# Splitting seven tables into high and low parts: VectorE reads the high part from PSUM instead of SBUF

## The chip, the cores and the metric

One Trainium2 chip, one of its cores. The metric is the device time of one execution in microseconds (us); lower is better. The core has five engines with queues of their own: TensorE (PE in the profile), VectorE (DVE), ScalarE (ACT), GpSimd (POOL) and SyncE (SP). An engine works through its own queue in order, and engines wait for one another on semaphores.

## The reference

A DLRM tower on 2,048 samples in fp32. Each sample has a dense vector of 128 and 26 ids, each id a row of its own table (128 wide).

```python
e = stack([tbl_0[ids[:, 0]], ..., tbl_25[ids[:, 25]]], axis=1)
combined = concatenate([dense[:, None, :], e], axis=1)          # 27 vectors of 128
interactions = einsum('bnd,bmd->bnm', combined, combined)
z = concatenate([dense, interactions[:, TRIU_I, TRIU_J]], axis=1)   # 351 pairs
h = concatenate([z, dense], axis=1)
h = maximum(h @ W_top1 + b_top1, 0); h = maximum(h @ W_top2 + b_top2, 0)
y = h @ W_top3
```

## The kernel before

**Tiling.** The samples go in 16 steps j of 128 samples; two steps are one unit u of 256. Rows reach the chip in two ways.

**Cold tables (16).** GpSimd issues one indirect DMA for each table and step (`gather`, line 322) into `rows`. TensorE turns them four at a time (`transposes`, line 358; called T0 to T3), and ScalarE takes them into `feats` (`take_turned`). `rows` has two buffers, so the gathers of step j wait for the turns of step j-2. In steps 0 and 1 a fifth batch of three gathers (`EXTRA`, T4) stands in for three hot tables. So the gathers of step 0 are numbers 1 to 19, those of step 1 are 20 to 38, those of step 2 are 39 to 54. The gathers have the GpSimd queue to themselves until the last steps.

**Hot tables (10, of 1,000 rows).** They lie in SBUF whole, and a lookup is a matmul with a one-hot matrix. [...] ScalarE writes the high part (`split`, line 558), VectorE subtracts it from the raw table (`split`, line 509). VectorE also makes the one-hot matrices (`make_onehot`, line 525), two for each lookup, by comparing `hot_ids` in SBUF with `numbers`, a row of row numbers in PSUM. A lookup (`lookup`, lines 370 and 372) is 16 matmuls, 8 chunks times high and low. On VectorE the head is written as a loop, `for t in range(NHOT): make_onehot(t); split(t)`, so two one-hots and one subtract take turns. Tables 0 to 6 (`EARLY = 7`) are needed in the first step; tables 7 to 9 are split later in the same loop.

**Products and layers.** TensorE forms the products of the 27 vectors of each sample in `quads` (PSUM, two banks, line 389; G pieces), which ScalarE and VectorE copy to `gram` (lines 622 and 500). They go through DRAM and come back as `z`, for three layers (H). VectorE zeroes `quads` at the start (`quads_clear`), and the first products are formed after lookup 6 of unit 0.

**Order.** The order on TensorE and ScalarE is written out by hand, a string of letters for each step. For step 0 it is

```python
FIRST = "S0 S1 S2 L0 T0 S3 L1 S4 L2 T1 S5 L3 S6 T2 L4 S7 T3 L5 S8 D L6 S9 T4".split()
```

S is a split (on ScalarE), L a lookup, T a turn (on TensorE; ScalarE takes each result), D places the dense vectors. Step 1 has lookups 0 to 4 of unit 1 between G pieces of step 0, then T0, T1, L4, T2. Step 2 begins with T3 and T4 of step 1, has lookups 5 to 9, T0 to T2, and M, VectorE's sum of two parts of W1 (line 550). Step 3 begins with T3 of step 2. A lookup of unit 0 waits for its table's `hot_ready`, which line 509 raises. SyncE loads `hot_ids` of the next unit after the one-hots of this one are made (line 237), and W1 and W2 after all ten subtracts.

Of the kernel before, what the change touches and what calls it, by code (L numbers as in the profile page):

```python
# [5 lines left out]
F32 = mybir.dt.float32  # L6
# [4 lines left out]
ACT = mybir.ActivationFunctionType  # L11
# [10 lines left out]
EARLY = 7  # L22
# [70 lines left out]
def dlrm(nc, dense_by_dim, ids, ids_by_unit, tables, W1, W2, smalls, out):  # L93
# [7 lines left out]
    TP = tables[HOT[0]].shape[0] // NCH  # L101
# [17 lines left out]
    with ExitStack() as ctx:  # L119
        def sb(name, shape, dt=F32):  # L120
            return ctx.enter_context(nc.sbuf_tensor(name, shape, dt))

        def ps(name, shape, dt=F32):
            return ctx.enter_context(nc.psum_tensor(name, shape, dt))

        def sem(name):
            return ctx.enter_context(nc.semaphore(name))
# [8 lines left out]
        hot_hi = sb("hot_hi", [P, NHOT, NCH, D], F32R)  # L136
        hot_lo = sb("hot_lo", [P, NHOT, NCH, D], F32R)
# [16 lines left out]
        quads = ps("quads", [P, GB, GQ, TILE])  # L154
        numbers = ps("numbers", [P, 2 * UNIT])

        last_gram = [gram[:, :, :].rearrange("p c s -> p (c s)")[:, a * NF * RUN:(a + 1) * NF * RUN].rearrange(
            "p (c s) -> p c s", s=RUN) for a in range(2)]
        last_z = [z[:, (NU - 1) % 2, :, :, :].rearrange("p c r s -> p (c r s)")[:, a * ZCH * SUB:(a + 1) * ZCH * SUB].rearrange(
# [6 lines left out]
        quads_clear, ones_ready = sem("quads_clear"), sem("ones_ready")  # L166
        w_loaded, w1_merged = sem("w_loaded"), sem("w1_merged")
        staged = [sem(f"staged{t}") for t in range(NHOT)]
        hi_ready, hot_ready = sem("hi_ready"), sem("hot_ready")
        first_ids_loaded, ids_loaded = sem("first_ids_loaded"), sem("ids_loaded")  # L170
        first_hot_ids_loaded = sem("first_hot_ids_loaded")
        hot_ids_loaded = [sem("hot_ids_loaded0"), sem("hot_ids_loaded1")]
# [17 lines left out]
        def raw(t):  # L190

            if t < EARLY - 1:
                flat, at = feats[0:TP, 2:4, :, :].rearrange("p a s f -> p (a s f)"), t
            elif t == EARLY - 1:
                flat, at = h1[0:TP, :, :].rearrange("p c n -> p (c n)"), 0
            elif t < NHOT - 1:
                flat, at = w1[0:TP, :, :].rearrange("p c n -> p (c n)"), t - EARLY
            else:
                flat, at = w2[0:TP, :, :].rearrange("p c n -> p (c n)"), 0
            return flat[:, at * NCH * D:(at + 1) * NCH * D]  # L200
# [290 lines left out]
        def take_products(eng, copy, j, b):  # L491
            u, a = j // 2, j % 2
            eng.wait_ge(quads_ready, GB * j + b + 1)

            if u > 0 and a == 0:
                eng.wait_ge(gram_stored, 32 * u)
            into = last_gram[a][:, :, b * GQ:(b + 1) * GQ]
            if u < NU - 1:
                into = gram[:, :, a * RUN + b * GQ:a * RUN + (b + 1) * GQ]
            copy(into, quads[:, b, :, 0:NF].rearrange("p g c -> p c g")).then_inc(quads_taken[b], 1)  # L500

        @block.vector
        def _(dve):
            nc.vector.memset(quads[:, :, :, :].rearrange("p b g c -> p (b g c)"), 0.0).then_inc(quads_clear, 1)
            nc.vector.memset(ones[:, :], 1.0).then_inc(ones_ready, 1)

            def split(t):
                dve.wait_ge(hi_ready, t + 1)
                nc.vector.tensor_tensor(hot_lo[0:TP, t, :, :].rearrange("p c d -> p (c d)"), raw(t),  # L509
                                        hot_hi[0:TP, t, :, :].rearrange("p c d -> p (c d)").bitcast(F32),  # L510
                                        ALU.subtract).then_inc(hot_ready, 1)

            def make_onehot(m):
                _, u, t = lookups[m]
                if u == 0 and t < FIRST_IDS:
                    dve.wait_ge(first_hot_ids_loaded, 16)
                else:
                    dve.wait_ge(hot_ids_loaded[t >= PARTS[1][0]], 16 * (u + 1))
                for c2 in range(2):

                    if m > 1 and c2 == 0:
                        dve.wait_ge(onehot_used, m - 1)
                    elif m > 1:
                        dve.wait_ge(sum_ready, sum_no[lookups[m - 2]] + 1)
                    nc.vector.tensor_tensor(  # L525
                        onehot[0:TP, (2 * m + c2) % OB, :, :],
                        hot_ids[0:TP, t, :].unsqueeze(1).to_broadcast([TP, HC, UNIT]),
                        numbers[0:TP, c2 * HC:(c2 + 1) * HC].unsqueeze(2).to_broadcast([TP, HC, UNIT]),
                        ALU.is_equal).then_inc(onehot_ready, 1)

            def weigh(u):
                dve.wait_ge(sum_taken, sum_no["H", u, O1 + O2 - 1] + 1)
                nc.vector.tensor_scalar(weighed[:, :], h2[:, 0, :], w3[:, 0:1], None, ALU.mult  # L533
                                        ).then_inc(weighed_part, 1)
                dve.wait_ge(weighed_part, u + 1)
                nc.vector.scalar_tensor_tensor(weighed[:, :], h2[:, 1, :], w3[:, 1:2], weighed[:, :],  # L536
                                               ALU.mult, ALU.add).then_inc(weighed_ready, 1)

            dve.wait_ge(numbers_ready, 1)
            for t in range(NHOT):  # L540
                make_onehot(t)
                split(t)
            for kind, at, k in work:
                if kind == "L" and NHOT <= lookup_no["L", at, k] + 2 < len(lookups):
                    make_onehot(lookup_no["L", at, k] + 2)
                elif kind == "G" and k == 2 * GS - 1:
                    take_products(dve, nc.vector.tensor_copy, at, 1)
                elif kind == "M":
                    dve.wait_ge(w_loaded, 16 * 5)
                    nc.vector.tensor_tensor(w1[:, 0, :], w1[:, 0, :], w1_tail, ALU.add).then_inc(w1_merged, 1)  # L550
                elif kind == "W":
                    weigh(at)

        @block.scalar
        def _(act):
            def split(t):
                act.wait_ge(staged[t], 32)
                nc.scalar.activation(hot_hi[0:TP, t, :, :].rearrange("p c d -> p (c d)"), raw(t), ACT.Copy
                                     ).then_inc(hi_ready, 1)

            def take_turned(j, k):
                n, first, count = turned_no[j, k], k * PB, PB
# [49 lines left out]
            for kind, at, k in work:  # L612
                if kind == "S":
                    split(k)
                elif kind == "T":
                    take_turned(at, k)
                elif kind == "D":
                    place_dense(at)
                elif kind == "L":
                    take_lookup(at, k)  # L620
                elif kind == "G" and k == GS - 1:
                    take_products(act, lambda o, i: nc.scalar.activation(o, i, ACT.Copy), at, 0)  # L622
                elif kind == "G" and k == 2 * GS - 1 and at == NS - 1:
                    act.wait_ge(quads_taken[0], NS)
                    act.wait_ge(quads_taken[1], NS)
                    store_products(act, last_scratch[1], last_gram[1], last_stored)
                elif kind == "H":
                    if at == 0 and k == 0:
                        act.wait_ge(w_loaded, 16 * 5)
                        act.wait_ge(w1_merged, 1)  # L630
                    take_layer(at, k)
# [46 lines left out]
```

## Time and profile before

| what | value |
|---|---|
| median of 3 runs | 382.11 us (381.33 to 384.54) |
| the profiled execution | 382.19 us, of which the span of the trace is 380.3 us |
| mean granted TensorE clock | 0.982 of full speed |
| busy share of the span | PE 89%, POOL 69%, DVE 55%, ACT 47% |
| gathers | 262, one every 1.25 us |

The span runs from the first to the last instruction of the trace; 1.9 us of the execution lie around it. Positions below are microseconds from the start of the span. An idle time stands in brackets with what ended it.

### The profile page before, as it was taken

Reading aid. Unit: us, or ns where it says so; the run is one execution under the profiler, and the core shown is the slowest. Engines: PE = TensorE matmul, PEld = TensorE weight load, DVE = VectorE, ACT = ScalarE, POOL = GpSimd, SP = SyncE. Lnnn points to the kernel's source line nnn. Section 1 sums busy time; section 2 is a strip of 40 time slices with the busy share of each in tenths; the row PEclk is TensorE's granted clock in tenths of the full one; section 3 lists DMA queues with packets and bytes.
Section 4 is the critical chain, followed back from the end, with each engine's and each line's share of the span. In section 5 each row is a group of like instructions: output and inputs, shape, how many; then the busy total and the mean of one; then the engine's idle time right before and its main releaser. Section 6 shows DMA issues by size and latency. Waiting matters only on the chain.

```text
span 380.3 us, 13326 instructions
## 1 busy us (share of the span) xinstructions
PE 336.8 (89%) x6058; PEld 308.0 (81%) x6058; DVE 208.1 (55%) x197; ACT 177.8 (47%) x251; POOL 264.0 (69%) x281
## 2 busy tenths in 40 slices
PE   0675998969999999989999999989999899976897
PEld 0664977958998899978898899978999899965796
DVE  2995993835476663846475663846466563500000
ACT  3463653543546354552545454462545455365132
POOL 6888877777777777777777777777777777740330
PEclk9996998989999999999999999999999999999999
DMA  7999182356225362256225362256325342252210
GB/s 208 255 268 293 44 302 62 101 161 184 85 69 189 92 192 71 87 179 198 69 71 188 93 198 66 69 194 176 99 64 195 83 132 71 63 183 96 74 36 3
DMA packets 30791, 50.05 MB, mean 132 GB/s; under 512 B 18387, under 2 KB 20463, under 8 KB 30736
## 3 DMA queue, kind: packets, MB, share of 16 engines
q1 hardware_dynamic: 21372, 30.16, 25.2%
q0 software_dynamic: 8768, 17.37, 17.4%
q10 hardware_dynamic: 596, 1.68, 1.5%
q8 instruction: 48, 0.79, 0.8%
q14 instruction: 7, 0.06, 0.1%
HBM read 38.68 MB, written 10.49 MB: 129 GB/s over the span
## 4 chain that ended last, share of the span: by engine, by line
PE 74%; POOL 15%; issue 6%; DVE 1%; ACT 1%; DMA 1%
PE sums L370 17%; POOL rows L322 15%; PE sums L372 15%; PE quads L389 12%; PE sums L409 10%; PE sums L420 7%; PE turned L358 6%; PE sums L400 4%; PE sums L435 1%; ACT h L600 1%; DVE weighed L536 1%; DMA rows<-table,all_ids 1%; DVE weighed L533 1%; PE sums L482 1%; DMA all_ids<-ids 0%
## 5 line engine op out<-in xcount | busy, mean ns | idle before, releaser
L322 POOL DMA_INDIRECT rows<-table,all_ids x262 | 256.1, 978 | 80.8 <-issue 78.0
L525 DVE TENSOR_TENSOR onehot<-hot_ids,numbers 125x1024 fp32r<-125x1024 int32 x154 | 181.3, 1218 | 108.3 <-PE sums L372 85.2
L370 PE MATMUL sums<-onehot,hot_hi 125*128 125x256 f32 x616 | 162.9, 301 | 13.9 <-DVE hot_lo L509 13.8
L372 PE MATMUL sums<-onehot,hot_lo 125*128 125x256 f32 x616 | 155.1, 288 | 0.1
L370 PEld LDWEIGHTS sums<-onehot,hot_hi 125*128 125x128 f32 x616 | 120.8, 196 | 15.9 <-issue 12.4
L372 PEld LDWEIGHTS sums<-onehot,hot_lo 125*128 125x128 f32 x616 | 120.7, 196 | 0.3 <-issue 0.3
L583 ACT ACTIVATE feats<-sums 128x256 f32<-128x256 f32 x77 | 53.1, 690 | 101.2 <-PE sums L372 94.1
L566 ACT ACTIVATE feats<-turned 128x512 f32<-128x512 f32 (+1 forms) x66 | 79.1, 1206 | 25.5 <-PE turned L358 25.5
L389 PE MATMUL quads<-feats 128*27 128x27 f32 x4096 | 56.4, 192 | 5.7 <-issue 3.4
L389 PEld LDWEIGHTS quads<-feats 128*27 128x27 f32 x4096 | 45.7, 104 | 18.8 <-issue 6.1
L358 PE MATMUL turned<-ident,rows 128*128 128x128 f32 x262 | 41.5, 282 | 14.2 <-DMA rows<-table,all_ids 12.5
L358 PEld LDWEIGHTS turned<-ident,rows 128*128 128x128 f32 x262 | 30.9, 144 | 18.5 <-DMA rows<-table,all_ids 13.8
L409 PE MATMUL sums<-z,w 117*128 117x256 f32 (+1 forms) x192 | 44.2, 365 | 0.0
L409 PEld LDWEIGHTS sums<-z,w 117*128 117x128 f32 x192 | 34.8, 189 | 4.5
L592 ACT ACTIVATE h<-sums,small 128x256 f32<-128x256 f32 (+1 forms) x32 | 14.8, 461 | 29.1 <-PE sums L409 29.1
L420 PE MATMUL sums<-h,w 128*128 128x256 f32 (+1 forms) x128 | 27.4, 367 | 0.0
L420 PEld LDWEIGHTS sums<-h,w 128*128 128x128 f32 x128 | 22.7, 190 | 2.6
L219 POOL DMA_DIRECT2D z<-last_scratch x12 | 7.1, 608 | 21.0 <-DMA last_scratch<-gram 20.9
L500 DVE COPY gram<-quads 128x432 f32<-128x432 f32 x16 | 9.6, 603 | 21.1 <-PE quads L389 21.1
L400 PE MATMUL sums<-dense_t,w 128*128 128x256 f32 (+1 forms) x64 | 18.5, 370 | 0.0
L533 DVE TENSOR_SCALAR weighed<-h,small 128x256 f32<-128x256 f32 x7 | 2.7, 387 | 27.9 <-ACT h L600 27.9
L622 ACT ACTIVATE gram<-quads 128x432 f32<-128x432 f32 x16 | 8.6, 536 | 11.8 <-PE quads L389 11.8
(44 smaller groups left out, 81.6 us busy)
## 6 DMA issues: line engine op xcount, KB each, us to landing
hot_ids<-ids_by_unit SPq DMA_DIRECT2D x15, 640.0 KB, 5.7
gram_scratch<-gram SPq DMA_DIRECT2D x7, 864.0 KB, 3.7
rows<-table,all_ids POOLq DMA_INDIRECT x262, 4.8
gram_scratch<-gram SPq DMA_DIRECT2D x7, 416.0 KB, 4.5
z<-gram_scratch SPq DMA_DIRECT2D x84, 29.2 KB
feats<-table SPq DMA_DIRECT2D x4, 448.0 KB
w<-table SPq DMA_DIRECT2D x3, 448.0 KB
dense_t<-dense_by_dim SPq DMA_DIRECT2D x8, 128.0 KB, 2.4
```

The lines of the kernel that those rows point to most:

```text
L322: nc.gpsimd.indirect_dma_start(out=rows[:, j % 2, f, :], out_offset=None, in_=tables[t], in_offset=bass.IndirectOffsetOnAxis(ap=all_ids[:, ...
L358: last = nc.tensor.transpose(turned[:, n % 2, i, :], rows[:, j % 2, f, :], ident[:, :])
L370: nc.tensor.matmul(sums[:, n % SB, 0:UNIT], hot_hi[0:TP, t, chunk, :], pick, start=(chunk == 0), stop=False)
L372: last = nc.tensor.matmul(sums[:, n % SB, 0:UNIT], hot_lo[0:TP, t, chunk, :], pick, start=False, stop=(chunk == NCH - 1))
L389: last = nc.tensor.matmul(quads[run * TILE:run * TILE + NF, b, i, 0:NF], one, one, start=True, stop=True)
L400: nc.tensor.matmul(into, w1[:, 0, units], dense_now[:, 0:SUB] if last_unit else dense_now, start=True, stop=False)
L409: last = nc.tensor.matmul(into, w1[0:ZP, 1 + c, units], z_now[0:ZP, c, :, :], start=False, stop=(c == ZCH - 1))
L420: last = nc.tensor.matmul(sums[:, n % SB, 0:width], w2[:, c, units], h1[:, c, 0:width], start=(c == 0), stop=(c == O1 - 1))
L525: nc.vector.tensor_tensor(onehot[0:TP, (2 * m + c2) % OB, :, :], hot_ids[0:TP, t, :].unsqueeze(1).to_broadcast([TP, HC, UNIT]), numbers[0: ...
L566: nc.scalar.activation(feats[:, j % 4, :, first:first + count].rearrange("p s f -> p f s"), turned[:, n % 2, 0:count, :], ACT.Copy).then_i ...
L583: nc.scalar.activation(feats[:, q:q + 2, :, 1 + NCOLD + t], sums[:, n % SB, 0:UNIT].rearrange("p (a s) -> p a s", a=2), ACT.Copy).then_inc ...
L592: nc.scalar.activation(h1[:, h, 0:width], sums[:, n % SB, 0:width], ACT.Relu, bias=bias1[:, h:h + 1]).then_inc(sum_taken, 1)
```

## The change

For tables 0 to 6, ScalarE writes the high part as before, waits for its own write, and then copies the high part into the two PSUM banks of `quads`. VectorE takes its second operand from there. The two banks hold one table at a time, so ScalarE's copy for table t waits until VectorE's subtract for table t-1 is done (`hot_ready`), and for table 0 until `quads` has been zeroed. Tables 7 to 9 stay as they were, since `quads` holds products by then.

```diff
+        high_copy = quads[0:TP, :, :, :].rearrange("p b g c -> p (b g c)")
...
             def split(t):
                 dve.wait_ge(hi_ready, t + 1)
-                nc.vector.tensor_tensor(hot_lo[0:TP, t, :, :].rearrange("p c d -> p (c d)"), raw(t),
-                                        hot_hi[0:TP, t, :, :].rearrange("p c d -> p (c d)").bitcast(F32),
+                high = hot_hi[0:TP, t, :, :].rearrange("p c d -> p (c d)").bitcast(F32) if t >= EARLY else high_copy
+                nc.vector.tensor_tensor(hot_lo[0:TP, t, :, :].rearrange("p c d -> p (c d)"), raw(t), high,
                                         ALU.subtract).then_inc(hot_ready, 1)
...
             def split(t):
                 act.wait_ge(staged[t], 32)
-                nc.scalar.activation(hot_hi[0:TP, t, :, :].rearrange("p c d -> p (c d)"), raw(t), ACT.Copy
-                                     ).then_inc(hi_ready, 1)
+                high = hot_hi[0:TP, t, :, :].rearrange("p c d -> p (c d)")
+                if t < EARLY:
+                    nc.scalar.activation(high, raw(t), ACT.Copy).then_inc(high_part, 1)
+                    act.wait_ge(high_part, t + 1)
+
+                    if t > 0:
+                        act.wait_ge(hot_ready, t)
+                    else:
+                        act.wait_ge(quads_clear, 1)
+                    nc.scalar.activation(high_copy, high.bitcast(F32), ACT.Copy).then_inc(hi_ready, 1)
+                else:
+                    nc.scalar.activation(high, raw(t), ACT.Copy).then_inc(hi_ready, 1)
```

## Rows read from the trace of the kernel before

**Rows 1.** The chain that ended last, 74 to 81 us: start, us, what.

```profile
75.61 0.94 POOL rows L322
76.56 0.30 issue
76.86 2.90 DMA rows<-table,all_ids
79.76 0.04 issue
79.80 0.93 PE turned L358 x4
```

**Rows 2.** Who waited for whom, whole span: total us, times, longest.

```profile
PE turned L358 <- DMA rows<-table,all_ids: 12.5, 6, 4.6
...
POOL rows L322 <- PE turned L358: 1.5, 5, 0.3
```

**Rows 3.** TensorE in order of time: start, us, operation, [idle before, releaser].

```profile
33.32 1.12 PE L358 MATMUL turned<-ident,rows 128*128 128x128 f32 x4 [4.55 <-DMA rows<-table,all_ids]
...
55.76 0.66 PE L358 MATMUL turned<-ident,rows 128*128 128x128 f32 x4 [0.21 <-DMA rows<-table,all_ids]
58.34 0.66 PE L358 MATMUL turned<-ident,rows 128*128 128x128 f32 x4 [1.93 <-DMA rows<-table,all_ids]
59.37 0.76 PE L358 MATMUL turned<-ident,rows 128*128 128x128 f32 x3 [0.37 <-DMA rows<-table,all_ids]
...
79.80 0.93 PE L358 MATMUL turned<-ident,rows 128*128 128x128 f32 x4 [3.61 <-DMA rows<-table,all_ids]
```

**Rows 4.** GpSimd in order of time, gathers 10 to 12 and 54.

```profile
14.37 1.84 POOL L322 DMA_INDIRECT rows<-table,all_ids  x1 [0.30 <-issue]
16.52 0.94 POOL L322 DMA_INDIRECT rows<-table,all_ids  x1 [0.30 <-issue]
17.77 1.85 POOL L322 DMA_INDIRECT rows<-table,all_ids  x1 [0.31 <-issue]
...
76.86 1.39 POOL L322 DMA_INDIRECT rows<-table,all_ids  x1 [0.30 <-issue]
```

**Rows 5.** VectorE in order of time, part of the head, and M.

```profile
14.17 1.22 DVE L509 TENSOR_TENSOR hot_lo<-feats,hot_hi 125x1024 fp32r<-125x1024 f32 x1
15.31 2.35 DVE L525 TENSOR_TENSOR onehot<-hot_ids,numbers 125x1024 fp32r<-125x1024 int32 x2
17.57 1.22 DVE L509 TENSOR_TENSOR hot_lo<-feats,hot_hi 125x1024 fp32r<-125x1024 f32 x1
...
36.25 1.22 DVE L525 TENSOR_TENSOR onehot<-hot_ids,numbers 125x1024 fp32r<-125x1024 int32 x1 [3.86 <-PE sums L372]
...
76.74 0.68 DVE L550 TENSOR_TENSOR w<-w,h 128x512 f32<-128x512 f32 x1
```

**Rows 6.** ScalarE in order of time, T0 to the split of table 4.

```profile
16.19 1.31 ACT L566 ACTIVATE feats<-turned 128x512 f32<-128x512 f32 x1
17.25 1.11 ACT L558 ACTIVATE hot_hi<-feats 125x1024 fp32r<-125x1024 f32 x1
18.23 0.69 ACT L583 ACTIVATE feats<-sums 128x256 f32<-128x256 f32 x1
18.66 1.12 ACT L558 ACTIVATE hot_hi<-feats 125x1024 fp32r<-125x1024 f32 x1
```

**Rows 7.** The load of `hot_ids` issued at 24.5 us, from issue to landing.

```profile
DMA to landing us min/median/max: 11.1/11.1/11.1
```

**Rows 8.** Windows: stretch, us, busy us (instructions) of each engine, granted TensorE clock, DMA share, GB/s.

```profile
28.00:32.00 4.00, 0.76 (x7) 0.56 (x5) 4.00 (x4) 1.97 (x3) 3.39 (x3) 1.00 1.03 271
...
78.00:80.00 2.00, 0.20 (x2) 0.20 (x3) 0.00 (x0) 0.06 (x1) 1.39 (x3) 1.00 0.50 155
80.00:82.00 2.00, 2.00 (x11) 2.00 (x11) 0.00 (x0) 1.19 (x1) 1.70 (x2) 0.51 0.39 101
82.00:84.00 2.00, 2.00 (x34) 1.87 (x35) 1.29 (x2) 0.07 (x1) 1.39 (x3) 0.64 0.34 78
```

More of the change, by code:

```diff
@@ L168, in dlrm @@
         staged = [sem(f"staged{t}") for t in range(NHOT)]
-        hi_ready, hot_ready = sem("hi_ready"), sem("hot_ready")
+        hi_ready, hot_ready, high_part = sem("hi_ready"), sem("hot_ready"), sem("high_part")
         first_ids_loaded, ids_loaded = sem("first_ids_loaded"), sem("ids_loaded")
```

## The prediction, made before the changed kernel ran

> **What bounds the kernel now.** I read the chain of waits first. From the end of the program back to 79.8 us it stays on TensorE; there it steps over a DMA to GpSimd and stays on the gathers back to the start [rows 1]. So the time is the start of one instruction, T3 of step 2 at 79.80, plus 300 us in which TensorE is the bound. The reader should see which number that gather has: it starts at 76.86 and is the 54th, the last of step 2, and the 53 before it stand in one unbroken line, one every 1.25 us (0.94 of work and 0.30 of issue). Second, the list of waits: TensorE waited for gathered rows six times, 12.5 us in all, while GpSimd waited for TensorE for 1.5 us in 262 gathers [rows 2]. Third, TensorE in order of time shows where: the waits end at 79.80, the last one took 3.61 us, so TensorE would have been there at 76.19 [rows 3]. After that it never waits for rows. A whole step takes TensorE some 21 us and GpSimd 16 x 1.25 = 20.0 us, so it is plausible that it never does again.
>
> Fourth, what delays those 54 gathers. Set GpSimd's order of time beside VectorE's [rows 4, 5]. Nearly all gathers take 0.94 us, but the one at 14.37 takes 1.84 and the one at 17.77 takes 1.85. VectorE's subtracts run from 14.17 and 17.57, 1.22 us each, and a long gather ends about when it would had it begun after the subtract (15.39 + 0.94 = 16.33 against 16.21). Six gathers at the head are so, at 14.37, 17.77, 21.17, 24.56, 27.96 and 31.36, one for each subtract of tables 1 to 6; the subtract of table 0 missed its gather. The rhythm holds itself: two one-hots and a subtract repeat every 3.40 us, two gathers and one long one (2 x 1.25 + 0.90) too. The one-hots, same size, same output type, same 1.22 us, but with one operand in PSUM, lengthen no gather. M at 76.74 has both operands in SBUF and gather 54 beside it took 1.39 [rows 4, 5]. So what separates the two kinds is the second SBUF operand, and the change takes it away from seven subtracts.
>
> **The change, part by part.**
>
> *The gathers.* Six stalls of 1.84 or 1.85 less 0.94 are 6 x 0.90 = 5.4 us, all ahead of gather 54. Tables 7 to 9 keep their form. Their subtracts lengthened three gathers, to 1.31, 1.84 and 1.84, by 2.2 us together; in the new phase the three can cost from nothing to 3 x 0.95 = 2.9, so this term lies between a gain of 2.2 and a loss of 0.7. I take zero, since once one has met a gather the rhythm repeats. M is moved with TensorE's progress: if it still meets gather 54 or an earlier one nothing changes, if it falls behind gather 54 another 0.45 (1.39 less 0.94) comes back; I take the middle, 0.2.
>
> *Landing.* Gather 54 landed 2.90 us after its issue [rows 1], at a time when the DMA engines were lightly loaded; that stays. In the head they are full (share 1.03 in 28 to 32 us, [rows 8]), so rows of step 0 may land less early than they are issued. That concerns T2 and T3 of step 0 and not gather 54.
>
> *VectorE.* The subtract with one operand in PSUM should take what the one-hot takes: 2.35 for two, against 1.22 for one subtract [rows 5]. No change, at most a few hundredths each way.
>
> *ScalarE.* Seven extra instructions of 125x1024 into PSUM, which no row shows. From below: the same shape into SBUF goes by in 18.23 - 17.25 = 0.98 us. From above: the take of 128x512 out of PSUM goes by in 17.25 - 16.19 = 1.06, so 1,024 elements at that rate would be 2.1 [rows 6]. I take 1.0, the nearer row in shape and source. Ahead of it comes the drain of ScalarE's own write, 1.11 less 0.98 plus a semaphore, 0.2. So 1.2 x 7 = 8.4 us more on ScalarE until 31 us. Does VectorE wait? Between the end of a subtract (15.39) and the start of the next (17.57) lie 2.2 us, and the copy needs 1.1 to 1.2 of them, so 1 us is left. ScalarE's work for one table is then a lookup's take 0.43, half a turn's take 0.53, the high part 0.98, drain 0.2 and copy 1.0, 3.1 us, within VectorE's 3.40. Walking it through with the waits, the copies end near 13.1, 16.5, 20.1, 23.3, 27.0 and 30.1 for tables 1 to 6, each 0.8 to 1.1 ahead of its subtract.
>
> *Queued behind the new waits on ScalarE:* the takes of lookups 0 to 4 and turns 0 to 2, which come up to 2.8 us later (take of T2 at 30.0 rather than 27.2). Who waits for them: TensorE, but three sums and two turned buffers are in flight. Lookup 5 needs the take of L2 (23.3), T3 needs that of T1 (24.8), L6 that of L3 (27.0), and TensorE gets there no sooner than 27 to 32. Cost nothing. If TensorE's own waits for rows were not there, it would cost about 1 us.
>
> *TensorE between.* With gather 16 ending 3.6 us earlier (four of the six stalls), T3 of step 0 starts near 29.7 instead of 33.32. Next after it is not all as early: one-hot 7 started at 36.25 [rows 5], and its ids, issued at 24.5, landed 11.1 us later, at 35.6 [rows 7]. So VectorE's part for tables 7 to 9 moves by about 1 us, TensorE by 2 to 3 until 52 us. Then T2 to T4 of step 1 have waits of 0.21, 1.93 and 0.37, which vanish, since their rows come 5 us earlier. Even with no gain at all before 52 us, TensorE would be at T3 of step 2 at 76.19 - 2.51 = 73.7. The rows of gather 54 land at 79.76 - 5.4 = 74.3, or 73.9 with M's share. So rows stay the last to end there, and the gain of the gathers arrives whole; TensorE would wait there 0.5 to 4 us.
>
> *Sum:* 382.19 - 5.4 - 0.2 = 376.6 us. The profiled execution is within 0.1 of the median of 382.11, so this stands for the median too.
>
> A rule of the Trainium skill bears on this. The page SBUF — State Buffer, section "Who interferes with whom", says that a VectorE instruction with two SBUF inputs contends with a GpSimd instruction that reads SBUF, and one with a single SBUF input does not; by that the sum stands. The same section reports that a tensor_tensor was not seen to hold up DMAs issued by GpSimd, and infers that making descriptors needs only the write side. By that half the long gathers would have another cause and the gain would be zero. The trace sides with the first half, six long gathers on six subtracts.
>
> **The rivals.**
>
> *The clock joins in.* After its 3.61 us wait TensorE ran at 0.51 in 80 to 82 and 0.64 in 82 to 84, at 1.2 GHz for about 3 us and 2.4 GHz elsewhere [rows 8]. About 1.5 us are lost there. The waits of 1.79 us (at 26.2) were followed by full clock. If TensorE comes late to T3 of step 2 (near 73), its wait is short and the clock may stay: 376.6 - 1.5 = 375.1. Against it: TensorE probably gets there at 70 to 72.
>
> *Partial cover.* TensorE arrives after 74.3, because the ids at 35.6 land later still (more gathers share the DMA engines) and ScalarE's copies are dear. It would have to be 3 us late at 52 us to leave 3 us of gain, 379.2. For it speaks only that VectorE has no idle time from 37.9 to 56.8.
>
> *The stall isn't lifted.* If something else about the subtract holds the gathers, or the gathers stall at new places by as much, the kernel stays at 382. Against it speak the one-hots beside unstalled gathers and M beside a stalled one.
>
> *Slower: ScalarE becomes the bound of the head.* Place: the loop copy, subtract, copy. Price: with c for the copy a table takes 2.1 + c on ScalarE, and what exceeds 3.40 delays VectorE six times. VectorE's idle time of 3.86 at 36.25, TensorE's 2.51 of waits in step 1 and its 3.61 before T3 of step 2 swallow 10.0 us, so it decides from 10.0 / 6 = 1.7 per table, c = 3.0 us. At c = 3.6 the result is 6 x 2.3 - 10 = 3.8 us slower, 386. Three times the nearest row is improbable.
>
> **How the numbers follow.** Forecast (376.0 to 377.4): 0.55. Clock as well: 0.18. Partial: 0.11. Not lifted: 0.11. Slower: 0.05. A change of 1% (3.8 us) is about what a measurement of this kernel can tell. Faster than 378.3: the first two and half of the partial case, 0.78. Slower than 385.9: 0.04. The rest 0.18. The range runs from the clock case less 0.5 for the late subtracts, 374.6, to the partial case, 379.0, and leaves out about 0.2. Time predicted: 376.6.
>
> **What would show it.** Right: gathers from 14 to 33 us all at 0.94; gather 54 starting at 71.4; three long ones left beside the subtracts of tables 7 to 9; T3 of step 2 near 74.2 with a releaser of gathered rows; subtracts of 1.22 us still every 3.40; copies near 1.0 to 1.1 us. Wrong: subtracts further apart than 3.40, VectorE waiting for ScalarE in the head, T3 of step 2 released by anything but rows, or a gather of 1.84 beside a subtract that reads PSUM. The prediction fails most likely at TensorE's arrival, the step that has no row of its own.

## The result, and the profile after

| | before | after |
|---|---|---|
| median | 381.94 us (4 runs) | 376.76 us (376.66 to 377.30, 4 runs) |
| ratio | 1 | 0.9849, 95% interval 0.9814 to 0.9884 |
| profiled execution, span | 382.19, 380.3 | 376.66, 374.8 |
| mean granted TensorE clock | 0.982 | 0.986 |

The forecast was 376.6. The time is right, the way to it only in part: of the 5.7 us that the gathers gained, 3.9 to 4.3 arrived at T3 of step 2, and the clock, which was one of the rivals, gave the rest. That the two came to the forecast within 0.2 us is luck.

The page's first part, busy time of each engine (two groups of instructions of its fifth part below it):

```profile
PE 334.8 (89%) x6058; PEld 305.7 (82%) x6058; DVE 207.4 (55%) x197; ACT 183.9 (49%) x258; POOL 257.8 (69%) x281
...
L324 POOL DMA_INDIRECT rows<-table,all_ids x262 | 250.0, 954 | 80.6 <-issue 78.9
L527 DVE TENSOR_TENSOR onehot<-hot_ids,numbers 125x1024 fp32r<-125x1024 int32 x154 | 180.9, 1217 | 104.3 <-PE sums L374 70.8
```

GpSimd is 6.2 us less busy with the same 281 instructions (264.0 before), ScalarE 6.1 us more with seven more. GpSimd in order of time, the stretch of the first long gathers of [rows 4], one late one, and gather 54:

```profile
14.14 0.94 POOL L324 DMA_INDIRECT rows<-table,all_ids  x1 [0.30 <-issue]
15.39 0.94 POOL L324 DMA_INDIRECT rows<-table,all_ids  x1 [0.31 <-issue]
16.64 0.94 POOL L324 DMA_INDIRECT rows<-table,all_ids  x1 [0.30 <-issue]
...
45.60 1.84 POOL L324 DMA_INDIRECT rows<-table,all_ids  x1 [0.30 <-issue]
...
71.13 0.94 POOL L324 DMA_INDIRECT rows<-table,all_ids  x1 [0.30 <-issue]
```

VectorE in the same stretch, and the tile `quads` in the first 40 us (operation, count, duration in ns as min/median/max):

```profile
15.13 1.21 DVE L512 TENSOR_TENSOR hot_lo<-feats,quads 125x1024 fp32r<-125x1024 f32 x1
17.19 2.35 DVE L527 TENSOR_TENSOR onehot<-hot_ids,numbers 125x1024 fp32r<-125x1024 int32 x2 [0.84 <-DMA hot_ids<-ids_by_unit]
19.46 1.22 DVE L512 TENSOR_TENSOR hot_lo<-feats,quads 125x1024 fp32r<-125x1024 f32 x1
```

```profile
L569 ACT ACTIVATE quads<-hot_hi x7: 1027/1029/1031, 6.6 to 30.9; 125x1024 f32<-125x1024 f32 x7
L512 DVE TENSOR_TENSOR hot_lo<-feats,quads x6: 1212/1214/1217, 11.7 to 29.6; 125x1024 fp32r<-125x1024 f32 x6
```

A subtract from 15.13 to 16.34 covers the start of the gather at 15.39, and the gather takes 0.94. No gather of the head is long; three are left beside the subtracts of tables 7 to 9 (1.19, 1.84, 1.84). Gather 54 starts at 71.13 instead of 76.86. The copy takes 1.03 us, the subtract is unchanged.

T3 of step 2, once in this execution and once in a second one of the same kernel (`after_again`, below):

```profile
75.49 0.63 PE L360 MATMUL turned<-ident,rows 128*128 128x128 f32 x4 [1.01 <-ACT feats L578]
```

```profile
75.94 0.55 PE L360 MATMUL turned<-ident,rows 128*128 128x128 f32 x3 [2.86 <-DMA rows<-table,all_ids]
```

It was 79.80 with 3.61 us idle [rows 3]. The releaser is ScalarE's take of T1 in the one and gathered rows in the other, half a microsecond apart: two bounds end together. The chain that ended last passes over the gathers and T3 in `after_again`, as before the change, but not in the first execution. There it runs through the load of unit 1's ids, the products of step 1, their store and their reload as z (shown under `ids_first_late_psum`). Its part from 25 to 42 us:

```profile
25.20 1.15 DVE onehot L527
26.34 0.02 issue
26.36 13.36 DMA hot_ids<-ids_by_unit
39.72 0.02 issue
39.74 1.23 DVE onehot L527
40.97 0.14 issue
41.11 0.55 PE sums L372
```

That is the head's new bound in this execution: the load of unit 1's ids takes 13.4 us to land (11.1 before, [rows 7]), VectorE waits 5.49 us for it, and TensorE sits idle 4.30 us before lookup 0 of unit 1. Behind T3 the windows show another clock than [rows 8], 1.00 instead of 0.51 and 0.64:

```profile
76.00:78.00 2.00, 2.00 (x22) 1.86 (x24) 0.82 (x1) 1.45 (x2) 1.55 (x2) 1.00 0.84 286
78.00:80.00 2.00, 2.00 (x76) 1.96 (x76) 1.54 (x2) 0.69 (x1) 1.39 (x3) 1.00 0.23 56
```

TensorE's first instruction of the first layer, before, then after, with the first use of the products read back behind it:

```profile
94.45 0.60 PE L400 MATMUL sums<-dense_t,w 128*128 128x256 f32 x2
```

```profile
89.08 0.60 PE L402 MATMUL sums<-dense_t,w 128*128 128x256 f32 x2
90.14 1.13 PE L411 MATMUL sums<-z,w 117*128 117x256 f32 x4 [0.46 <-DMA z<-gram_scratch]
```

So 4.31 us were won up to T3 (79.80 to 75.49) and another 1.06 from there to the first layer (14.65 us before, 13.59 now). That makes 5.4 us, and the spans differ by 5.5. The full clock behind T3 is worth more than that 1.06: from the start of T3 to the end of the lookup behind it TensorE took 2.5 us instead of 4.0, and of these 1.5 us it lost 0.5 again before the first layer (in `after_again` it lost none).

### The profile page after: what moved, and what is told of

It reads as the page before. It is cut to its first block, busy times and chain, and to the rows that moved or that the text cites. A ratio compares the mean times of both kernels' runs of the same rounds, so it can differ in the third digit from the quotient of the medians.

```text
span 374.8 us, 13340 instructions
## 1 busy us (share of the span) xinstructions
PE 334.8 (89%) x6058; PEld 305.7 (82%) x6058; DVE 207.4 (55%) x197; ACT 183.9 (49%) x258; POOL 257.8 (69%) x281
## 3 DMA queue, kind: packets, MB, share of 16 engines
q10 hardware_dynamic: 596, 1.68, 1.5%
## 4 chain that ended last, share of the span: by engine, by line
PE 78%; DMA 9%; DVE 5%; SPq 3%; issue 2%; ACT 2%; DVEq 0%
PE sums L372 19%; PE sums L374 17%; PE quads L391 13%; PE sums L411 10%; DMA hot_ids<-ids_by_unit 7%; PE sums L422 7%; PE turned L360 7%; PE sums L402 3%; DVE onehot L527 3%; SPq L261 2%; DMA gram_scratch<-gram 1%; PE sums L437 1%; ACT h L612 1%; DVE weighed L538 1%; DMA z<-gram_scratch 1%
## 5 line engine op out<-in xcount | busy, mean ns | idle before, releaser
L324 POOL DMA_INDIRECT rows<-table,all_ids x262 | 250.0, 954 | 80.6 <-issue 78.9
L372 PE MATMUL sums<-onehot,hot_hi 125*128 125x256 f32 x616 | 160.9, 299 | 21.4 <-DVE hot_lo L512 17.1
L374 PE MATMUL sums<-onehot,hot_lo 125*128 125x256 f32 x616 | 152.8, 285 | 0.0
L372 PEld LDWEIGHTS sums<-onehot,hot_hi 125*128 125x128 f32 x616 | 118.8, 193 | 24.5 <-issue 18.0
L374 PEld LDWEIGHTS sums<-onehot,hot_lo 125*128 125x128 f32 x616 | 119.1, 193 | 0.0
L604 ACT ACTIVATE h<-sums,small 128x256 f32<-128x256 f32 (+1 forms) x32 | 14.7, 460 | 29.2 <-PE sums L411 29.2
```

What stands on the lines that cost most here:

```text
L324: nc.gpsimd.indirect_dma_start(out=rows[:, j % 2, f, :], out_offset=None, in_=tables[t], in_offset=bass.IndirectOffsetOnAxis(ap=all_ids[:, ...
L372: nc.tensor.matmul(sums[:, n % SB, 0:UNIT], hot_hi[0:TP, t, chunk, :], pick, start=(chunk == 0), stop=False)
L374: last = nc.tensor.matmul(sums[:, n % SB, 0:UNIT], hot_lo[0:TP, t, chunk, :], pick, start=False, stop=(chunk == NCH - 1))
L604: nc.scalar.activation(h1[:, h, 0:width], sums[:, n % SB, 0:width], ACT.Relu, bias=bias1[:, h:h + 1]).then_inc(sum_taken, 1)
```

## The experiments

Each set was run beside the kernel before on one chip: 383.14 us median in the first set (13 runs), 382.48 in the second (18), 383.38 in the third (23). Single runs of one kernel spread by about 2 us each way, so the ratio to its own set's kernel before is the figure to compare, and the places within a trace say more than a microsecond of time. From the first layer to the end the fourteen traces take 284.4 to 287.5 us, without an order that follows the edits, so what is won ahead of the first layer can be hidden in the time.

| kernel | median, us | ratio (95%) | gather 54 starts | T3 of step 2 | released by | first layer |
|---|---|---|---|---|---|---|
| before | 381.94 | 1 | 76.86 | 79.80 | rows | 94.45 |
| changed | 376.76 | 0.9849 (0.9814 to 0.9884) | 71.13 | 75.49 | take of T1 | 89.08 |
| `after_again` | 377.08 | 0.9862 (0.9817 to 0.9908) | 71.26 | 75.94 | rows | 88.73 |
| `copy_only` | 383.05 | 0.9982 (0.9944 to 1.002) | 77.61 | 80.74 | rows | 95.2 |
| `psum_no_copy` | 377.58 | 0.9865 (0.9826 to 0.9904) | 71.61 | 75.69 | take of T1 | 88.6 |
| `late_psum` | 375.69 | 0.9839 (0.9775 to 0.9904) | 69.28 | 74.60 | take of T1 | 88.10 |
| `ids_first` | 377.27 | 0.9877 (0.9845 to 0.9909) | 71.84 | 76.18 | rows | 91.10 |
| `ids_first_late_psum` | 376.24 | 0.9873 (0.9819 to 0.9928) | 69.34 | 74.10 | take of T1 | 87.1 |
| `before_ids_first` | 382.83 | 1.0004 (0.9968 to 1.0041) | 77.08 | 80.11 | rows | 95.2 |
| `before_warm` | 385.10 | 1.0106 (1.0046 to 1.0167) | 77.43 | 81.62 | rows | 94.58 |
| `fill` | 377.32 | 0.9841 (0.9812 to 0.9871) | 71.98 | 76.58 | rows | 89.16 |
| `fill_ids_first` | 376.17 | 0.9806 (0.9777 to 0.9836) | 71.22 | 75.65 | rows | 87.84 |
| `before_fill` | 380.60 | 0.9929 (0.9904 to 0.9954) | 77.20 | 80.78 | rows | 92.72 |
| `before_warm12` | 383.65 | 1.0011 (0.9979 to 1.0044) | 76.82 | 81.94 | rows | 95.2 |

**`after_again`**, the changed kernel as it is.

> The changed kernel once more, unaltered, as the control of this set. Expected 376.8 within 0.5 us, with 54 gathers free of the head's long ones. Open is whether the load of the next unit's ids again takes 13 us to land (11.1 before the change) and VectorE again waits about 5.5 us for it: if the denser gathers cause this, it repeats; if it was the chance of one execution, it lands near 35.6 us again.

The slow landing repeats: 14.0 us, and 6.1 us of waiting by VectorE. It isn't the chance of one execution. Its T3 is the second one shown above.

**`copy_only`**

```diff
-                high = hot_hi[0:TP, t, :, :].rearrange("p c d -> p (c d)").bitcast(F32) if t >= EARLY else high_copy
+                high = hot_hi[0:TP, t, :, :].rearrange("p c d -> p (c d)").bitcast(F32)
```

> ScalarE makes the PSUM copies with all their waits, but VectorE's subtract still takes both operands from SBUF. Theory (the second SBUF operand holds the gathers): six gathers of 1.84 us stay in the head, gather 54 starts near 76.9, time 382 (381.5 to 383). Rival (the new waits on ScalarE shift the subtracts against the gathers, and that is what frees them): the long gathers go, time near 377.

The theory holds, the rival falls. GpSimd and VectorE of this kernel in order of time:

```profile
15.09 1.85 POOL L324 DMA_INDIRECT rows<-table,all_ids  x1 [0.30 <-issue]
17.24 0.94 POOL L324 DMA_INDIRECT rows<-table,all_ids  x1 [0.30 <-issue]
18.49 1.84 POOL L324 DMA_INDIRECT rows<-table,all_ids  x1 [0.30 <-issue]
```

```profile
14.90 1.22 DVE L512 TENSOR_TENSOR hot_lo<-feats,hot_hi 125x1024 fp32r<-125x1024 f32 x1
16.03 2.35 DVE L527 TENSOR_TENSOR onehot<-hot_ids,numbers 125x1024 fp32r<-125x1024 int32 x2
18.29 1.22 DVE L512 TENSOR_TENSOR hot_lo<-feats,hot_hi 125x1024 fp32r<-125x1024 f32 x1
```

Same copies, same waits, but the operand is in SBUF, and the gather that starts 0.2 us into a subtract takes 1.85 again. Seven gathers of the head are long here (1.72 to 1.85). The whole gain goes with them.

**`psum_no_copy`**

```diff
-                    nc.scalar.activation(high, raw(t), ACT.Copy).then_inc(high_part, 1)
-                    act.wait_ge(high_part, t + 1)
...
-                    nc.scalar.activation(high_copy, high.bitcast(F32), ACT.Copy).then_inc(hi_ready, 1)
+                    nc.scalar.activation(high, raw(t), ACT.Copy).then_inc(hi_ready, 1)
```

> VectorE's subtract takes its second operand from PSUM, but ScalarE writes nothing there (it holds zeros, so the low parts of tables 0 to 6 are left out as a computation). It prices the seven copies and their waits. Theory (the copies are covered by VectorE's 3.40 us rhythm): the same 376.8 within 0.5. Rival (the copies make lookups and takes late and so TensorE late at T3 of step 2): 375 to 376, with T3 of step 2 earlier than 75.5 us.

The same time as with the copies (377.58 against 377.08), T3 at 75.69. The seven copies and their waits cost nothing that these runs can tell. The ids landed after 14.7 us here too, so ScalarE's copies aren't what delays them.

**`late_psum`**

```diff
-                high = hot_hi[0:TP, t, :, :].rearrange("p c d -> p (c d)").bitcast(F32) if t >= EARLY else high_copy
+                high = numbers[0:TP, 0:1].to_broadcast([TP, NCH * D]) if t >= EARLY else high_copy
```

> The changed kernel, and the subtracts of tables 7 to 9 also take one operand from PSUM (a row number spread over the tile, so the low parts of these three are left out as a computation). It frees the last three gathers that could be held. Theory (after the change TensorE's own arrival sets T3 of step 2, not the gathers): gather 54 starts about 2 us earlier, near 69, and the time stays at 376.8 within 0.5. Rival (gathers are still the bound): the time falls by those 2 us, to 374.8.

Gather 54 starts 2 us earlier (69.28), T3 only 0.9 to 1.3 us earlier than in the two executions of the changed kernel, released by the take of T1. So the gathers aren't what holds T3 there, as the theory has it, yet only a third to a half of those 2 us is cut off (1.0 of 1.9 against the one execution, 0.6 of 2.0 against the other). The time can't settle it: its four runs lie between 373.9 and 378.3. The profiled span is 2.3 us shorter than the changed kernel's; 1.0 of that is there at the first layer, the rest falls in the 284.4 us behind it, the shortest of all traces.

**`ids_first`**

```diff
-            for t in range(EARLY, NHOT):
-                load_table(sp, t)
-            load_hot_ids(1, 0)
+            load_table(sp, EARLY)
+            load_hot_ids(1, 0)
+            for t in range(EARLY + 1, NHOT):
+                load_table(sp, t)
```

> The changed kernel with one move on SyncE's queue: the load of unit 1's ids is issued ahead of the loads of tables 8 and 9. In two executions of the changed kernel these ids landed 13.4 and 14.0 us after their issue and VectorE waited 5.5 and 6.1 us for them. Theory (that late load is what costs TensorE its lead before T3 of step 2): VectorE's wait goes, lookup 0 of unit 1 starts near 37 instead of 40 to 41, T3 of step 2 starts 1 to 2 us sooner than 75.5, and its releaser is again the gathered rows; time 375.5, or no gain where the longer wait there lets the clock fall to 1.2 GHz again. Rival (the wait for ids is hidden): T3 of step 2 stays at 75.5 and the time at 376.8.

The ids land after 10.5 us, lookup 0 of unit 1 starts at 36.84 instead of 41.11, and TensorE has finished T2 of step 2 by 73.2. Part of the lead of 4 us was gone by then: before the first products, at 42.33, TensorE waited 3.22 us for a take on ScalarE. What was left of it the rows of gather 54 took (issued at 71.84, landed 4.30 us later), and then the clock falls. T3 doesn't come 1 to 2 us sooner, as expected, but 0.2 to 0.7 later. Its T3 and its windows:

```profile
76.18 0.97 PE L361 MATMUL turned<-ident,rows 128*128 128x128 f32 x4 [2.98 <-DMA rows<-table,all_ids]
```

```profile
74.00:76.00 2.00, 0.00 (x0) 0.00 (x0) 0.43 (x1) 1.08 (x2) 1.39 (x3) 1.00 0.89 316
76.00:78.00 2.00, 1.82 (x9) 1.82 (x10) 0.00 (x0) 0.81 (x1) 1.49 (x2) 0.59 0.30 88
78.00:80.00 2.00, 2.00 (x13) 2.00 (x11) 1.03 (x1) 0.38 (x1) 1.60 (x2) 0.55 0.52 96
```

From T3 to the first layer it takes 14.92 us, as before the change. A lead of a microsecond became idle time, with 1.2 GHz behind it: no gain in the time, the case that the expectation had allowed for.

**`ids_first_late_psum`**, both edits.

> The move of the ids load and, in addition, the subtracts of tables 7 to 9 with one PSUM operand (their low parts are left out as a computation). Gather 54 then starts near 69. Theory (rows and TensorE's arrival end within 2 us of each other at T3 of step 2, so each alone gives little and both together give more): T3 of step 2 near 73, time 374. Rival (something behind, the reload of the products as z, bounds by then): T3 of step 2 near 73 but the first layer still not before 89, time 375 to 376.

T3 at 74.10 with 1.01 us idle, first layer at 87.1, but 376.24 in the time. T3 and the first layer stand earlier than in any other trace, a microsecond behind the theory's 73, and the time is 2 us above its 374. TensorE waits 0.80 us for z at the first layer. In the first execution of the changed kernel, where that wait is 0.46 us, the products of step 1 are done at 71.1 and z is there at 90.1. Between them the chain shows one store of 4.55 us and then SyncE issuing loads of about 0.8 us each (first and last pieces):

```profile
72.93 4.55 DMA gram_scratch<-gram
...
77.50 0.94 SPq L261
78.43 0.04 issue
78.47 0.79 SPq L261
...
87.12 2.97 DMA z<-gram_scratch
90.14 1.56 PE sums L411 x6
```

A third bound, then, already at work in that execution. With the 3 us of spread behind the first layer, how much of the missing 2 us it takes can't be told from these traces.

**`before_ids_first`**, the same move of the ids load in the kernel before.

> The kernel before with only the move of the ids load. Theory (before the change gathered rows are the bound and the ids are not): nothing, 382 to 383, T3 of step 2 near 79.8 by rows. Rival (the ids load was already late there): 1 to 2 us faster.

Nothing in the time, as the theory has it. Before the change the ids aren't the bound.

**`before_warm`**

```diff
+                if (j, k) == (2, NB - 1):
+                    m = sum_no["L", 2, 0]
+                    pe.wait_ge(sum_taken, m - SB + 1)
+                    for i in range(22):
+                        nc.tensor.matmul(sums[:, m % SB, 0:P], ident[:, :], ident[:, :], start=True, stop=True)
                 pe.wait_ge(rows_loaded[j % 2][k], 16 * len(batch) * (j // 2 + 1))
```

> The kernel before with 22 added 128x128 matmuls (results unused) on TensorE ahead of T3 of step 2, where it sits idle for 3.61 us. They take some 3 us, so T3 starts at the same time. It prices the clock term alone. Theory (the idle wait there puts TensorE at 1.2 GHz for 3 us and the change wins part of its gain by shortening it): the windows from 80 to 84 us show full clock, the lookup after T3 takes 2.1 instead of 3.4 us, time 1.4 us less than before. Rival (the clock falls anyway, or what is won is waited away behind): no change.

The matmuls took 5.1 us, not 3, until 81.16. It wasn't they that set T3, though the next expectation says so: TensorE then still waited 0.46 us for rows, which landed 4.15 us after the issue of gather 54 at 77.43, not 2.90. Still, the first layer starts at 94.58, 0.1 later than before although T3 was 1.8 later. The windows say why, 1.00 where before had 0.51 and 0.64:

```profile
80.00:82.00 2.00, 1.54 (x14) 1.35 (x13) 0.00 (x0) 0.00 (x0) 1.70 (x2) 1.00 0.35 87
82.00:84.00 2.00, 2.00 (x19) 1.97 (x17) 0.66 (x1) 1.25 (x1) 1.39 (x3) 1.00 0.30 70
```

From T3 to the first layer it takes 12.96 us, 1.7 less than the 14.65 of before. The other traces with this order agree: 14.5 to 15.1 us in the four with 1.2 GHz behind T3 (before, `copy_only`, `ids_first`, `before_ids_first`), 12.8 to 13.6 in the seven at full clock. The time itself is 1% worse than before, although the profiled span is not; that difference I can't explain.

**`before_warm12`**, the same with 12 matmuls.

> The kernel before with 12 added matmuls in the wait at T3 of step 2. The 22 of the run before took 5.1 us and delayed T3 to 81.62, while the clock stayed at full and the lookup behind it took 2.1 us. Twelve take 2.8 us and fit. Theory (the clock term is worth 1.4 us): T3 at 79.8 and the first layer's start 1.4 us earlier than 94.5, time 381. Rival: no change.

It missed: the rows came at 81.9, 5.1 us after the issue of gather 54 instead of 2.9, TensorE sat idle 2.51 us in spite of the matmuls, and the time is that of before. The clock stayed at 1.00 and T3 to the first layer took 13.2 us, which repeats the clock's part, but the test of the time by itself failed.

**`fill`**

```diff
+FOURTH = "L0 t L1 g0 g1 g2 g3 L2 g4 g5 L3 g6 g7 T0 H0 T1 L4 H1 T2 H2 H3".split()
...
-    steps = [FIRST, SECOND, THIRD] + [ODD if j % 2 else EVEN for j in range(3, ns - 1)] + [LAST, AFTER]
+    steps = [FIRST, SECOND, THIRD, FOURTH] + [ODD if j % 2 else EVEN for j in range(4, ns - 1)] + [LAST, AFTER]
```

(Here `t` is T3 of the step before; `ODD` begins with `t L0 g0 g1 L1`.)

> The changed kernel with one move in the order of step 3: lookup 0 of unit 2 comes ahead of T3 of step 2, and lookup 1 right behind it. TensorE then works where it sat idle for 1.0 to 2.9 us. Theory (TensorE's place at T3 of step 2 is still the point through which the time passes, rows or take of T1, whichever is later): 1 to 2 us faster than the changed kernel, 375 to 376. Rival (the reload of the products as z, which ends 19 us after the products of step 1, bounds the first layer by then): no gain, 376.8, with a longer wait for z ahead of the first layer.

No gain (377.32), but not as the rival has it: its trace shows no wait for z. T3 came at 76.58, after 1.35 us of waiting for rows that landed 4.55 us after the issue of gather 54 at 71.98.

**`fill_ids_first`**, this order and the earlier ids load.

> The same move and the ids load ahead of tables 8 and 9. With the ids load alone, T3 of step 2 started at 76.18 by rows after 2.98 us idle, and the clock fell. Theory (the lead that the earlier ids give was waited away there and at the clock): now it pays, 374.5 to 375.5. Rival (z bounds): the same as the order alone within 0.5 us.

376.17, just above the range. T3 at 75.65 by rows, 1.68 us idle, full clock behind it.

**`before_fill`**, this order in the kernel before.

> The kernel before with only the move in the order of step 3. Theory (before the change the time passes through the 3.61 us wait for rows at T3 of step 2): lookup 0 fills 2.1 us of the wait and the clock stays at full, together some 3 us, 379 to 379.5. Rival (waits behind it take that back): 382 to 382.5.

Before the change the order is worth 0.7% (0.9929), close to the 3 us expected: lookup 0 fills part of the wait (1.73 us are left) and the clock stays up. So the time did pass through that wait. On the changed kernel alone it gives nothing that can be measured (0.9841 against 0.9849 and 0.9862). Together with the ids load it gives 0.9806, in its profiled execution the first layer at 87.84. That is the lowest ratio of this study, and its interval (0.9777 to 0.9836) lies below the centre of the changed kernel's; but the two intervals overlap, so a gain over the changed kernel isn't shown.

## Why the prediction was right, and where not, point by point

*The bound at 79.80.* Right. `before_fill`, which only puts work into that wait, is faster, and `before_ids_first`, which touches another resource, is not.

*The second SBUF operand.* Right, and shown from both sides: `copy_only` has all the ScalarE work and waits and keeps the long gathers, `psum_no_copy` has the PSUM operand and nothing else and loses them. The six stalls are gone, 5.4 us; the late three cost 2.05 us instead of 2.16. Gather 54 starts 5.73 us earlier; the rest of that is the queue itself, whose first gather starts at 2.65 instead of 2.84. M did fall behind gather 54, but its 0.45 us isn't in the 5.73: beside M the gather was longer (1.39 against 0.94), it didn't start later.

By the page SBUF — State Buffer of the Trainium skill, section "Who interferes with whom", two SBUF inputs contend with a GpSimd instruction that reads SBUF and one does not: the runs agree, 1.84 against 0.94 us. Its inference that a tensor_tensor leaves the issue of GpSimd's DMAs alone doesn't hold for these indirect gathers, by the same numbers.

*Copies covered by VectorE's rhythm.* Right. The copy took 1.03 us against the 1.0 taken; the rival in which ScalarE bounds the head didn't come. VectorE never waited for ScalarE there, and `psum_no_copy` is no faster.

*Landing: "at a time when the DMA engines were lightly loaded; that stays".* Wrong twice. [rows 8] show the stretch from 78 us on; gather 54 was issued at 76.86, and the stretch before reads

```profile
76.00:78.00 2.00, 0.20 (x2) 0.00 (x0) 1.43 (x2) 2.00 (x3) 1.70 (x2) 1.00 0.97 378
```

with a DMA share of 0.97, while the store of step 1's products was under way (it landed at 78.79). And the landing didn't stay: 2.90 us before, 4.64 in `after_again`, 4.30 in `ids_first`, 4.55 in `fill`. I had the rows at 73.9 to 74.3; they came at 75.9. Issued earlier, the gather has nearly the whole store beside it (71.34 to 75.71 in `after_again`) and not its last 2 us. That this is the cause isn't shown: in `before_warm` and `before_warm12` the gather was issued as late as before (77.43 and 76.82) and took 4.15 and 5.07 us.

*TensorE's arrival: "TensorE by 2 to 3 until 52 us", "gets there at 70 to 72".* Wrong, and this is the step that had no row. I held the landing of the ids at 35.6 us. They landed at 39.7 and 38.6 (in the first execution 1.9 us of that are a later issue), so lookup 0 of unit 1 started at 41.11 and 40.00 against 40.44 before: no lead at all. At T0 of step 1 TensorE was later than before, 54.53 and 53.11 against 52.21. The three waits for rows in step 1 did vanish, less 1.0 us of a new wait for ScalarE's take, and lookup 5 of unit 1 started at 59.66 and 58.21 against 59.78. TensorE finished T2 of step 2 at 74.5 (73.1) and then, in the first execution, waited 1.01 us for ScalarE's take of T1. I had left that wait out of the arrival; it is 1.01 us in each of the four traces in which it is what released T3.

That the ids land later with denser gathers is read from a contrast, not isolated: 10.5 to 12.3 us in the five traces with long gathers in the head and the ids behind all tables, 13.2 to 14.8 in the five without long gathers, ScalarE's copies or not.

*"At 1.2 GHz for about 3 us and 2.4 GHz elsewhere".* A wrong reading, and a term that was missing. Before the change the clock was also low from 32.3 to 39.1 us and from 59.6 to 63.0, the latter behind the three waits of step 1. Before, then after:

```profile
60.00:62.00 2.00, 2.00 (x11) 2.00 (x11) 0.06 (x1) 1.10 (x2) 1.39 (x3) 0.50 0.18 47
```

```profile
60.00:62.00 2.00, 2.00 (x50) 1.86 (x49) 1.04 (x1) 1.22 (x3) 1.70 (x2) 1.00 0.35 103
```

From lookup 5 of unit 1 to the end of T2 of step 2 TensorE took 16.41 us before, 14.82 and 14.87 after. These 1.5 to 1.6 us stand in no term of the prediction. With them TensorE came to T3 1.7 and 3.1 us earlier, although it had no lead at 41 us. The low stretch there is in all six traces with long gathers in the head and in none of the eight without. The one at 32 us didn't vanish in the changed kernel but moved to about 40 us, to the wait for the ids.

*"So rows stay the last to end there, and the gain of the gathers arrives whole."* This is the term that failed: 4.3 us (3.9 in the second execution) arrived of 5.7. What made up for it is the rival *the clock joins in*, given 0.18. Its price was 1.5; 1.06 and 1.86 us were found in the two executions, 1.7 in `before_warm`. Partial cover and the clock came together, and I had treated them as exclusive. They are linked: what makes TensorE late at T3 also shortens its idle time there. In these traces all idle times of 2.98 to 3.80 us at T3 were followed by 1.2 GHz and all up to 2.86 us by 2.4 GHz. `ids_first` is the other side of it, on time, idle for 2.98 us, and slow afterwards. So the sum of the two moves less than either. But `after_again`, idle for 2.86 us at full clock, was 0.12 us from that, so that both executions kept the clock was in part luck.

## What to carry to other kernels

Where one engine issues gathers without a break, lay its durations beside VectorE's instructions and look for a rhythm: operands, not sizes, told the harmful instruction from its harmless neighbour here. An engine that gets faster issues its transfers into other company, so the landing times of before need not hold for it or for the transfers beside it; read the DMA share at the issue, not behind it. And a wait can cost its length plus the slow clock behind it (3.61 and 1.5 us here), so a bound that moves within a few microseconds may trade the one for the other. Look for every low stretch of the clock before the change, since each may vanish with its wait. Work from behind the wait, pulled ahead of it, took back 2.7 us (0.7%) before the change and nothing measurable after it.

## What the runs showed of the hardware that wasn't expected

- The 128-row gather number 54 landed 2.90 to 3.08 us after its issue in three traces (before, `copy_only`, `before_ids_first`), about 3.5 in `before_fill`, and 4.15 to 5.07 us in six others, two of them kernels that differ from before only by matmuls (`before_warm`, `before_warm12`).
- A load of 640 KB of ids, queued behind table loads, took 10.5 to 12.3 us to land with gathers held in the head, and 13.2 to 14.8 us with gathers every 1.25 us. Ahead of two tables, in kernels with gathers every 1.25 us, it took 10.5 and 9.9.
- Twenty-two fp32 128x128 matmuls of the identity took 5.1 us, 0.23 each, at full clock, where a transpose of the same size, also fp32, takes 0.15 (four in 0.60). In the trace each such matmul is two instructions (44 for the 22), each transpose one.
- Idle waits of 3.61 us (before) and 2.98 us (`ids_first`) at T3 of step 2 were followed by 1.2 GHz, one of 2.86 us (`after_again`) and one of 2.51 us (`before_warm12`) by 2.4 GHz. The length of one wait doesn't decide it: before the change, waits of 0.21, 1.93 and 0.37 us with only turns between them (55.5 to 59.4 us) were followed by 1.2 GHz too.
